# Softmax row sums taken from the exponential's accumulator instead of a ones column in the matmul, and four row tiles of attention output in one PSUM bank

**Profile.** One profiled execution on the slowest core, in us unless ns is written; L12 is line 12 of the kernel. 1 busy time (PEld: TensorE's weight loads), 2 busy tenths in 40 slices (PEclk: granted clock), 3 DMA queues, 4 the chain that ended last, 5 costly groups with the idle time before them and its releaser, 6 DMA issues.

```text
span 1193.9 us, 22874 instructions
## 1 busy us (share of the span) xinstructions
PE 1136.0 (95%) x8000; PEld 1018.5 (85%) x8000; DVE 926.7 (78%) x2248; ACT 829.2 (69%) x1312; POOL 494.1 (41%) x252
## 2 busy tenths in 40 slices
PE   7999999999999999989999999999999999999997
PEld 6787898889878988978898888789988998878987
DVE  5976697877668989866687776779998676668886
ACT  1766586676457987856676675567997874457897
POOL 5840014980010499991105960011599990001000
PEclk9999999999999999999999999999999999999999
DMA  9100300100312001000300101230011000000001
GB/s 304 52 1 1 142 1 1 36 1 2 141 49 94 2 19 54 1 2 1 142 1 1 37 1 40 103 139 4 1 37 36 1 2 1 1 1 1 1 2 36
DMA packets 30222, 44.53 MB, mean 37 GB/s; under 512 B 3360, under 2 KB 21920, under 8 KB 30112
## 3 DMA queue, kind: packets, MB, share of 16 engines
q1 hardware_dynamic: 27696, 42.48, 10.0%
q10 hardware_dynamic: 2416, 0.59, 0.2%
HBM read 38.87 MB, written 4.19 MB: 36 GB/s over the span
## 4 chain that ended last, share of the span: by engine, by line
PE 66%; DVE 10%; ACT 6%; issue 5%; POOL 4%; DVEq 0%; ACTq 0%; POOLq 0%
PE psum L678 21%; PE psum L695 13%; PE psum L551 9%; PE psum L556 7%; PE psum L558 6%; PE psum L557 6%; PE psum L628 3%; DVE scores L982 3%; POOL mask L1109 2%; ACT scores L790 2%; POOL edges L1114 2%; ACT scores L797 1%; ACT turned L803 1%; DVE stats L907 1%; DVE turned L996 1%
## 5 line engine op out<-in xcount | busy, mean ns | idle before, releaser
L678 PE MATMUL psum<-vals,turned 128*128 128x129 f32 x3072 | 422.7, 283 | 17.0 <-DVE turned L996 7.5
L678 PEld LDWEIGHTS psum<-vals,turned 128*128 128x128 f32 x3072 | 372.5, 192 | 24.6 <-DVE turned L996 9.2
L982 DVE CUSTOM_DVE_ANT_0 scores<-psum,mask 128x1024 f32<-128x1024 f32 x192 | 233.5, 1217 | 33.5 <-PE psum L551 19.9
L1101 POOL TENSOR_SCALAR rstd<-mean_var 128x4 f32<-128x4 f32 x64 | 14.1, 221 | 515.3 <-DVE mean_var L913 495.5
L797 ACT ACTIVATE scores<-scores,shift_by 128x1024 f32<-128x1024 f32 x192 | 218.8, 1144 | 6.2 <-DVE shift_by L989 4.9
L1109 POOL TENSOR_SCALAR mask<-adj_in 128x1024 bf16<-128x1024 int32 x55 | 204.2, 3714 | 39.2 <-DVE scores L982 35.1
L1114 POOL TENSOR_SCALAR edges<-adj_in 128x1024 fp32r<-128x1024 int32 x53 | 194.9, 3697 | 2.0 <-DVE mask L894 1.5
L551 PE MATMUL psum<-ident_r,scores_r 128*128 128x128 f32 x1536 | 187.5, 253 | 7.5 <-ACT scores L797 6.1
L803 ACT ACTIVATE turned<-psum 128x512 f32<-128x512 f32 x270 | 155.2, 590 | 48.1 <-PE psum L551 46.6
L551 PEld LDWEIGHTS psum<-ident_r,scores_r 128*128 128x128 f32 x1536 | 155.4, 140 | 17.3 <-ACT scores L797 7.4
L790 ACT ACTIVATE scores<-scores,s_col 128x1025 f32<-128x1025 f32 x128 | 146.6, 1145 | 32.8 <-DVE scores L982 28.6
(11 more groups left out here) (142 smaller groups left out, 1956.0 us busy)
## 6 DMA issues: line engine op xcount, KB each, us to landing
adj_in<-in_adj SPq DMA_DIRECT2D x32, 1024.0 KB, 9.0
xs<-in_x SPq DMA_DIRECT2D x16, 256.0 KB, 3.2
out_x<-h_nat SPq DMA_DIRECT2D x16, 256.0 KB, 2.4
raw_w_hh<-in_L_gnn_w_hh SPq DMA_DIRECT2D x1, 192.0 KB, 7.8
raw_w_ih<-in_L_gnn_w_ih ACTq DMA_DIRECT2D x1, 192.0 KB, 8.0
raw_weight<-in_L_gnn_weight SPq DMA_DIRECT2D x1, 192.0 KB, 7.9
raw_W<-in_L_gnn_W ACTq DMA_DIRECT2D x2, 64.0 KB, 6.0
w_vals<-in_L_gnn_W ACTq DMA_DIRECT2D x2, 64.0 KB, 9.1
```

The source lines that it names most:

```text
L678: m = pe.matmul(acc(k, L, t), tile_of(turned_of(k, L, t), i), vals[k][:, i, 0:VW], start=t % 2 == 0 and i == 0, stop=i == T - 1, skip_grou ...
L982: dve.tensor_tensor_reduce(scores_of(k, L, t), logit.rearrange("p b n -> p (b n)"), mask[k][:, t, :], 1.0, LOWEST, ALU.add, ALU.max, top_o ...
```

**Timings so far.**

| before | |
|---|---|
| median of 3 executions | 1197.33 us (1194.2 to 1197.95) |
| time of the profiled execution | 1195.69 us |
| span in its profile | 1193.9 us |
| PE matmuls busy | 1136.0 us (95%) |
| PE weight loads busy | 1018.5 us (85%) |
| DVE busy | 926.7 us (78%) |
| ACT busy | 829.2 us (69%) |
| POOL busy | 494.1 us (41%) |
| largest line of the chain that ended last | PE L678 (`weigh`), 21% |

**Reference program.**

```python
h = relu(layernorm(x))
logits = ...                                  # [1024, 1024], from h; att0 has a full product, att2 and att3 a sum of two vectors
e = where(adj > 0, leaky_relu(logits), -9e15) # att2: no leaky_relu
attention = softmax(e, axis=-1)               # exp(e - rowmax) / rowsum
x = x + elu(attention @ values (+ h @ W_1 in att0))
```

**Change tried.** The exponential of ACT (`probs`) gets an accumulator output, which writes the row sum of what it computes into `row_sum`. The values lose their column of ones, so that each `weigh` matmul has 128 columns in place of 129, and four row tiles of 128 columns fill one PSUM bank. DVE takes reciprocals of four row sums at a time from SBUF (`scale`), as a step of its own that needs only the exponentials; `mixed` runs once per half graph, over 512 columns, or as four instructions of 128 columns in att0. `s1` no longer writes the ones. The list of costs, the three planner constants and two waits on setup products change too.

```diff
@@ -128,6 +128,7 @@
         s1_col = [sb(f"s1_col{k}", [P, T]) for k in SLOTS] * PAIRS
         s1_minus = [sb(f"s1_minus{k}", [P, T]) for k in SLOTS] * PAIRS
         shift_by = [sb(f"shift_by{k}", [P, T]) for k in SLOTS] * PAIRS
+        row_sum = [sb(f"row_sum{k}", [P, T]) for k in SLOTS] * PAIRS
         rsum = [sb(f"rsum{k}", [P, T]) for k in SLOTS] * PAIRS
 
         ident = sb("ident", [P, P])
@@ -208,9 +209,9 @@
             "stats": {"DVE": 0.8}, "mean_var": {"DVE": 0.33}, "rstd": {"POOL": 1.4}, "shift": {"DVE": 0.2},
             "h_nat": {"ACT": 0.8, "DVE": 0.6}, "turn": {"PE": 0.38}, "hT": {"ACT": 0.5, "DVE": 0.6},
             "hT_split": {"DVE": 1.15}, "nat_split": {"DVE": 1.06}, "q": {"PE": 0.7}, "q_hi": {"ACT": 0.59}, "q_lo": {"DVE": 0.67},
-            "vals": {"PE": 0.45}, "vals_out": {"ACT": 0.36, "DVE": 0.34}, "s1": {"DVE": 0.42}, "own": {"PE": 0.9}, "own_out": {"ACT": 0.52, "DVE": 0.6},
-            "s2": {"PE": 0.65}, "logits": {"PE": 1.48}, "best": {"DVE": 1.18}, "less": {"DVE": 0.22}, "leaky": {"ACT": 1.32}, "probs": {"ACT": 1.05},
-            "pturn": {"PE": 0.37}, "keep": {"ACT": 0.5, "DVE": 0.61}, "weigh": {"PE": 0.9}, "mixed": {"DVE": 0.6},
+            "vals": {"PE": 0.45}, "vals_out": {"ACT": 0.36, "DVE": 0.34}, "s1": {"DVE": 0.22}, "own": {"PE": 0.9}, "own_out": {"ACT": 0.52, "DVE": 0.6},
+            "s2": {"PE": 0.65}, "logits": {"PE": 1.48}, "best": {"DVE": 1.18}, "less": {"DVE": 0.22}, "leaky": {"ACT": 1.32}, "probs": {"ACT": 1.17},
+            "pturn": {"PE": 0.37}, "keep": {"ACT": 0.5, "DVE": 0.61}, "weigh": {"PE": 0.893}, "scale": {"DVE": 0.2}, "mixed": {"DVE": 0.62},
             "elu": {"ACT": 0.54}, "x": {"DVE": 1.4},
             "gather": {"PE": 0.95}, "sum_hi": {"ACT": 0.5, "DVE": 0.6}, "sum_lo": {"DVE": 0.61},
             "gate": {"PE": 1.4}, "gate_out": {"ACT": 0.64}, "r_n": {"DVE": 0.65}, "n_sum": {"DVE": 0.61}, "n": {"ACT": 0.68},
@@ -220,9 +221,9 @@
         LANDING = {"load_x": 4.0, "load_adj": 5.0, "store": 3.0}
         LATENCY = {"PE": 0.25, "ACT": 0.15, "DVE": 0.15, "POOL": 0.15, "SP": 0.1}
         WARM_GAP, WARM_SHARE, WARM_COST = 1.5, 0.7, 0.08
-        HEAD_START = (1057, 263, 391, 115, 172, 157, 85, 75)
-        SETUP_LEAD = 1304.0
-        DVE_PRICE = 0.36
+        HEAD_START = (711, 249, 324, 273, 45, 59, 16, 26)
+        SETUP_LEAD = 1200.0
+        DVE_PRICE = 0.06
 
         needs, holds = {}, {}
 
@@ -274,7 +275,7 @@
             if L == "att0":
                 for h in range(H):
                     step("q", k, h, after=[("hT_split", k, L, h), ("setup_out", "g0")], takes=("bank", (k, "q", h), 1), until=[("q_lo", k, h)])
-                    step("q_hi", k, h, after=[("q", k, h), ("setup_out", "v0"), ("setup_out", "v23")])
+                    step("q_hi", k, h, after=[("q", k, h), ("setup_out", "v0"), ("setup_out", "v23"), ("setup_out", "W3")])
                     step("q_lo", k, h, after=[("q_hi", k, h)])
                     step("own", k, h, after=[("vals", k, L, g) for g, r in enumerate(GROUPS) if h in {t // TH for t in r}], takes=("bank", (k, "own", h), 1), until=[("own_out", k, h)])
                     step("own_out", k, h, after=[("own", k, h), ("hT_split", k, L, h)])
@@ -294,11 +295,11 @@
                     step("pturn", k, L, t, h, after=[("probs", k, L, t)], takes=("bank", (k, L, "pturn", t, h), 1), until=[("keep", k, L, t, h)])
                     step("keep", k, L, t, h, after=[("pturn", k, L, t, h), ("keep", k, L, t - 1, 0) if t else None], takes=("turned", (k, L, t), 1), until=[("weigh", k, L, t, i) for i in range(H)])
                     last = ("weigh", k, L, t, h - 1) if h else ("weigh", k, L, t - 1, H - 1) if t else None
-                    step("weigh", k, L, t, h, after=[("keep", k, L, t, h), ("s1", k, L), last] + [("own_out", k, i) for i in range(H) if L == "att0"], takes=("bank", (k, L, "acc", t // 2), 1), until=[("mixed", k, L, t // 2)])
-            for g, r in enumerate(GROUPS):
-                step("mixed", k, L, g, after=[("weigh", k, L, r[-1], H - 1)] + [("own_out", k, h) for h in sorted({t // TH for t in r}) if L == "att0"])
+                    step("weigh", k, L, t, h, after=[("keep", k, L, t, h), ("s1", k, L), last] + [("own_out", k, i) for i in range(H) if L == "att0"], takes=("bank", (k, L, "acc", t // TH), 1), until=[("mixed", k, L, t // TH)])
             for h in range(H):
-                step("elu", k, L, h, after=[("mixed", k, L, g) for g, r in enumerate(GROUPS) if h in {t // TH for t in r}])
+                step("scale", k, L, h, after=[("probs", k, L, h * TH + TH - 1)])
+                step("mixed", k, L, h, after=[("weigh", k, L, h * TH + TH - 1, H - 1), ("scale", k, L, h)] + [("own_out", k, h)] * (L == "att0"))
+                step("elu", k, L, h, after=[("mixed", k, L, h)])
                 step("x", k, L, h, after=[("elu", k, L, h)])
                 if L == "att3":
                     step("store", k, h, after=[("x", k, L, h)])
@@ -326,7 +327,7 @@
                              until=[("gate_out", k, l, h, g) if g < 3 else ("n_sum", k, l, h)])
                         if g < 3:
                             step("gate_out", k, l, h, g, after=[("gate", k, l, h, g)] + [("gather", k, l, i, PARTS - 1) for i in range(H)]
-                                 + [("setup_out", "wg_in", i) for i in range(GRU_LAYERS)])
+                                 + [("setup_out", "wg_in", i) for i in range(GRU_LAYERS)] + [("setup_out", "w_hh", i) for i in range(3)])
                     step("r_n", k, l, h, after=[("gate_out", k, l, h, 0), ("gate_out", k, l, h, 2)])
                     step("n_sum", k, l, h, after=[("r_n", k, l, h), ("gate", k, l, h, 3)])
                     step("n", k, l, h, after=[("n_sum", k, l, h)])
@@ -378,6 +379,8 @@
                     return {"DVE": {"wg_in": 1.1, "v23": 0.7, "bias": 0.8, "w_hh": 0.6, "g0": 0.6}.get(name[1], 0.3)}
                 if name[0] in ("mask", "edges") and name[1] >= 2:
                     return {"POOL": 3.7}
+                if name[0] == "mixed" and name[2] == "att0":
+                    return {"DVE": 1.07}
                 if name[0] == "gate":
                     return {"PE": 0.7 if name[4] >= 2 else 1.4}
                 if name[0] == "vals_out" and name[2] == "att3":
@@ -510,7 +513,7 @@
 
         def acc(k, L, t):
 
-            return bank_of(k, L, "acc", t // 2)[:, t % 2 * VW:(t % 2 + 1) * VW]
+            return tile_of(bank_of(k, L, "acc", t // TH), t % TH)
 
         def groups_of(h):
             return [g for g, r in enumerate(GROUPS) if h in {t // TH for t in r}]
@@ -671,14 +674,14 @@
             def weigh(k, L, t, h):
                 if t == 0:
                     pe.wait_ge(*made("s1", k, L))
-                if t % 2 == 0 and h == 0:
-                    take(k, L, "acc", t // 2)
+                if t % TH == 0 and h == 0:
+                    take(k, L, "acc", t // TH)
                 pe.wait_ge(*made("keep", k, L, t, h))
                 for i in range(h * TH, (h + 1) * TH):
-                    m = pe.matmul(acc(k, L, t), tile_of(turned_of(k, L, t), i), vals[k][:, i, 0:VW], start=t % 2 == 0 and i == 0, stop=i == T - 1, skip_group_check=True)
+                    m = pe.matmul(acc(k, L, t), tile_of(turned_of(k, L, t), i), vals[k][:, i, 0:D], start=t % TH == 0 and i == 0, stop=i == T - 1, skip_group_check=True)
                 m.then_inc(*signal("weigh", k, L, t, h))
-                if h == H - 1 and t == GROUPS[t // 2][-1]:
-                    read_by(k, L, "acc", t // 2, last=("mixed", k, L, t // 2))
+                if h == H - 1 and t % TH == TH - 1:
+                    read_by(k, L, "acc", t // TH, last=("mixed", k, L, t // TH))
 
             def gather(k, l, h, c):
                 if c == 0:
@@ -769,6 +772,7 @@
                 if k < 2:
                     act.wait_ge(*made("setup_out", "v0"))
                     act.wait_ge(*made("setup_out", "v23"))
+                    act.wait_ge(*made("setup_out", "W3"))
                 act.activation(half_of(part_hi[k], h), bank_of(k, "q", h), ACT.Identity, bias=v0_s2[:]).then_inc(*signal("q_hi", k, h))
 
             def vals_out(k, L, g):
@@ -794,7 +798,7 @@
             def probs(k, L, t):
                 p = scores_of(k, L, t)
                 act.wait_ge(*made("less" if L == "att2" else "leaky", k, L, t))
-                act.activation(p, p, ACT.Exp, bias=shift_by[k][:, t:t + 1]).then_inc(*signal("probs", k, L, t))
+                act.activation(p, p, ACT.Exp, bias=shift_by[k][:, t:t + 1], accum_out=row_sum[k][:, t:t + 1]).then_inc(*signal("probs", k, L, t))
 
             def keep(k, L, t, h):
                 act.wait_ge(*made("pturn", k, L, t, h))
@@ -803,8 +807,7 @@
                 act.activation(half_of(turned_of(k, L, t), h), bank_of(k, L, "pturn", t, h), ACT.Copy).then_inc(*signal("keep", k, L, t, h))
 
             def elu(k, L, h):
-                for g in groups_of(h):
-                    act.wait_ge(*made("mixed", k, L, g))
```

(42 more changed lines are left out.)

**Forecast.** PE was taken as the bound, its matmuls busy 1136.0 of 1193.9 us. 1197.3 less 2.6 (column), less about 2 (DVE and longer-lived banks), gave 1192.5 us, 8 in 10 between 1183 and 1202.

**After the run.** The kernel now needs 1.0% more time.

The changed kernel is slower: 1208.8 us (1205.65 to 1210.54, 4 executions) against 1196.55 us (1194.2 to 1197.95, 4 executions), a ratio of 1.0101 with a 95% interval of 1.0074 to 1.0129. In the profile the span goes from 1193.9 to 1208.7 us.

What follows compares the result with a forecast made beforehand.

Steps and rivals of the forecast that it cites:

- The column less on 3072 matmuls: Value products in the attention layers: 128 columns in place of 129 take away 2.6 us, nearly all on the path.
- The accumulator costs ACT 16 to 39 us: ACT's 192 exponentials: accumulator read-out adds 16 to 39 us, for which ACT has room on average but not everywhere.
- the longer exponential: Attention layers: it delays transposes where ACT and DVE are near full; 8 us exposed gives 1203 us; slower has 0.20.
- DVE's relief and the longer-lived banks: DVE loses about half of 96 reciprocals (15.7 us in all) and their wait; with the banks, about 2 us less.
- the sum: Whole kernel: 1197.3 less 2.6, less about 2 from DVE and the longer-lived banks, so 1192.5 us.
- The planner's constants: Order of work: they shift work between graphs and from ACT to DVE, moving the time several us either way.
- the new order starves PE at the start or end: PE at the kernel's start or end: a named way to end slower; slower has chance 0.20.

Runs made afterwards that it cites:

- the third order: Whole change re-planned with exponential cost 1.33 in place of 1.17 us and three other planner constants, against the kernel before: 1207.95 us, ratio 1.0085.

**Why the prediction was wrong.**

The main cause that the runs show is the packing of four row tiles into one bank, with all their multiplications after the last product. In the order of work of the kernel before (the old order) all else of the change took 1198.2 us, as long as the kernel before (1198.2 us beside it), and the whole change took 1206.0 us: 7.8 us more, where a gain was forecast. The accumulator alone made 1198.2 into 1200.2 us there. In its own, re-planned order the changed kernel took 1207.3 to 1208.8 us, 0.3% more by the ratios. In its profile PE gets its work later: idle time and the dummy matmuls that are to hold its clock up grew from 86.8 to 98.7 us, 11.9 of the 14.8 us between the spans, and the stretches at the lower PE clock, most of which follow waits, from 10.2 to 30.7 us. How much of that the banks cause in the new order, and how much the order itself, is not settled.

- *The column less on 3072 matmuls saves 2.6 us, 0.85 ns each.* Mis-sized. It was worked out as 1/129 of the 110 ns from one matmul to the next. The median spacing fell by 0.43 ns, from 121.9 to 121.4 ns, 1.3 us in all; eight products take 0.88 us with 128 columns as with 129. In the old order the column together with the ones no longer written gave 2.0 us.
- *The accumulator costs ACT 16 to 39 us, which mostly fall into its idle time.* Right. It is 36.4 us, 189 ns for each of 192, and costs 2.6 us of time in the old order by the ratio (0.22%). Without it the changed kernel still took 1209.35 us, 1.0068 of the kernel before against 1.0093 to 1.0101 with it, so by the ratios the danger that the prediction named, the longer exponential, is not what made most of the loss; the intervals overlap.
- *DVE's relief and the longer-lived banks together give about 2 us.* This is the step that failed. (With 2.0 us the sum comes to 1192.7 us; 1192.5 us takes 2.2.) The relief came: reciprocals fell from 15.7 to 8.2 us and the multiplications of two layers from 27.2 to 22.0 us. But the banks of four cost 7.8 us in the old order, and the prediction gave no reason for a gain from them. In this kernel DVE reads a bank only when its last row tile is done, so what it did in two steps it does in one, late, and what stands behind that in DVE's order can wait: at one place PE's wait for a copy grew from 0.67 to 1.90 us, behind four multiplications of 1.13 us in place of two of 0.61 us. That this makes the 7.8 us is not shown. Over the whole trace PE's idle time ahead of the value products that DVE's copies end fell from 8.5 to 6.6 us, and of the 7.8 us between the two traces 3.8 us lie in steps that touch a stretch at the lower clock. With an early DVE step kept, and the real multiplication of the first pair left out, the time was 1202.0 us, so lateness may be a quarter of the cost by the ratios to the kernel before (1.0064 and 1.0049, against 1.0006 with two in a bank); the intervals of the first two overlap, and the rest of this step is not explained. The Trainium skill, "PSUM — Partial Sum Buffer", section "PSUM bank collisions raise a hardware error", says that two engines may not be in one bank and the same partitions at once, not even at different addresses; no run here tried it.
- *The planner's constants can move the time several us either way, counted as nothing in the sum.* Here the order seems to have added to the loss. The changed kernel gave 1.0093 to 1.0101 of the kernel before in its own order, 1.0064 in the old one and 1.0085 in a third; the intervals overlap, so its share is about 0.3%, and not surely more than nothing. The prediction named as a danger that the new order starves PE at the start or end. At the start it did: in the first 100 us PE was busy for 82.45 in place of 88.58 us. The transposes of the gated layer, which the change does not touch, wait 8.0 in place of 1.1 us, and as long in the new order without the accumulator or with banks of two. That an order is made for its steps showed most where the banks alone were undone in the new order: 1218.4 us. The new list of costs gives the exponential 1.17 us where the trace shows 1.144 and 0.189, together 1.33 us; the third order was planned with 1.33 us and was slower than the kernel before all the same. DVE got 35 more copies (77.1 to 100.5 us); its lower price in the plan is not shown to be the reason, since the third order, with a price above that of the kernel before, has 26 more.
- *PE's clock was not in the sum.* The mean granted clock was 0.986 to 0.990 in ten executions of the changed kernel and 0.991 to 0.997 in those of the kernel before. With medians of 0.988 and 0.995, PE lost up to 0.012 x 1208 = 14.5 us and 0.005 x 1197 = 6.0 us to the lower level, a difference of up to 8 us. Most falls follow waits, and some of the dummies ran at the lower level, so this is not to be added to the 11.9 us above; how much of it is the waits' own doing no run here separates.

**What to carry to other kernels.**

Where each engine has a fixed order and the limiting engine is 95% busy, price a change by what waits for the steps that it moves, and not by the busy time that it takes away: here 13 us less of reciprocals and multiplications on DVE came with 12 us more of idle time and dummy matmuls on PE. Where a bank is read only when it is full, packing more results into it puts off the first read. Test such a change in the old order first, one part at a time, and then let the planner loose, with costs measured after the change.

**What the runs showed of the hardware.**

- The accumulator output of ACT's exponential is an instruction of its own, 189 ns for 128x1, more than the 82 ns of DVE's read-out before.
- Behind the same wait of PE of 1.83 us, the next 16 products ran at the lower level in one execution (granted clock 0.50, 3.64 us) and at the higher in another (1.00, 2.13 us).
- Dummy matmuls that are put in to hold the clock up can be a cost themselves: 20 of them took 4.5 us after the wait they were to fill was over, at the lower level all the same (granted clock 0.51 from 86 to 96 us).
